# Second dense attention: GpSimd takes three of eleven gate multiplies, and extra unread matmuls stand in front of some scores

## The edit

The three-block multiplies of the tiles 2, 5 and 8 of each second pass go from VectorE to GpSimd, with a signal of their own (PG). Whoever waited for the multiply of such a tile (TensorE's products with the values, and ScalarE before it writes the same SGM buffer again) waits for the signal of the engine that does it. And in front of the scores of some tiles TensorE computes products of the identity with itself, read as bf16, into a bank that the scores then overwrite: with the 22 steps of a pair numbered from 0, four at step 12 (tile 1 of the second pass), one each at the steps 9, 11, 13, 14 and 15, and in the first pair one each at the steps 0 to 8 too. Nothing reads them.

```diff
--- before.py
+++ after.py
@@ -330,6 +330,8 @@
                 HEADS = [sig(f"heads_in{i if first else i + 2}") for i in range(2)]
                 MOUT = sig("max_out")
                 MIN = [sig("max_in0"), sig("max_in1")]
+                PG = sig("pool_gated")
+                BY_POOL = (2, 5, 8)
                 W = (wq, wk)
                 BB = (bq, bk)
                 NX = len(wq)
@@ -461,6 +463,12 @@
 
                     return ps != p % 2
 
+                def gated_to(e, p, last):
+
+                    e.wait_ge(DG, (p, max(t for t in range(last + 1) if t not in BY_POOL)))
+                    if last >= BY_POOL[0]:
+                        e.wait_ge(PG, (p, max(t for t in BY_POOL if t <= last)))
+
                 def rows_in(e, p):
 
                     e.wait_ge(HEADS[p // 4 % 2], p // 4)
@@ -512,6 +520,11 @@
                         return e.op.matmul(PS[:, bk, :], Kx[p // 4 % 2][lo:lo + rows, j, kb * 128:kb * 128 + 128],
                                            Qx[p // 4 % 2][lo:lo + rows, j, hf * 512:hf * 512 + 512], start=True,
                                            stop=True)
+
+                    def unread(bk):
+                        ones = ident[:].bitcast(BF16)
+                        e.op.matmul(PS[:, bk, :].rearrange("p (a n) -> p a n", a=2), ones[:, 0:128],
+                                    ones.unsqueeze(1).broadcast_to([128, 2, 256]), start=True, stop=True)
 
                     def one(what, *i):
                         nonlocal n, ring
@@ -574,6 +587,10 @@
                             rows_in(e, p)
                             if gated(p, ps):
                                 e.wait_ge(ONES, ("ones", p // 4 % 2))
+                            at = 11 * ps + t
+                            for _ in range(4 if at == 12 else 1 if at in (9, 11, 13, 14, 15) or at < 9 and p == 0
+                                           else 0):
+                                unread(bk)
                             for x in range(nu):
                                 y = u0 + x
                                 last = score(bk + x, p, y // 4, y % 2, y // 2 % 2, KG if gated(p, ps) else KS)
@@ -586,7 +603,7 @@
                             if first:
                                 e.wait_ge(PW, (p, kb, 1, 1))
                             else:
-                                e.wait_ge(DG, (p, (4 * kb + 3) // 3))
+                                gated_to(e, p, (4 * kb + 3) // 3)
                             if kb == 0:
                                 take(e, PVB, ("pv", p), (AC if first else DV, ("os", p)))
                             for side in range(2):
@@ -670,7 +687,7 @@
                                 x = 11 * p + t
                                 dst = SGM[x % 3][:, 0:nu, :]
                                 if x > 2:
-                                    e.wait_ge(DG, ((x - 3) // 11, (x - 3) % 11))
+                                    e.wait_ge(PG if (x - 3) % 11 in BY_POOL else DG, ((x - 3) // 11, (x - 3) % 11))
                             else:
                                 dst = P[:, u0:u0 + nu, :]
                                 if p:
@@ -823,7 +840,7 @@
                             if mate(p) is not None:
                                 for side in range(2):
                                     maxima(mate(p), k, 1 - side)
-                        elif what == "tile" and i[1]:
+                        elif what == "tile" and i[1] and i[2] not in BY_POOL:
                             p, ps, t = i
                             u0, nu = TILES[t]
                             o = P[:, u0:u0 + nu, :]
@@ -897,7 +914,13 @@
                         return e.op
 
                     def one(what, *i):
-                        if what == "bias":
+                        if what == "tile" and i[1] and i[2] in BY_POOL:
+                            p, ps, t = i
+                            o = P[:, 3 * t:3 * t + 3, :]
+                            e.wait_ge(AC, (what, *i))
+                            e.op.tensor_tensor(o, o, SGM[(11 * p + t) % 3][:, 0:3, :], ALU.mult).then_inc(
+                                *PG.up((p, t)))
+                        elif what == "bias":
                             loaded(e)
                             e.wait_ge(DV, ("xn", 7))
                             e.op.tensor_tensor(X[:], X[:], bc3(row[:]), ALU.add).then_inc(*PO.up("bias"))
```

## What the kernel has to compute

```python
q = _split_heads(x @ Wq.T + bq)
k = _split_heads(x @ Wk.T + bk)
v = _split_heads(x @ Wv.T + bv)
scale = HEAD_DIM ** 0.5
scores = jnp.einsum('bhqd,bhkd->bhqk', q, k) / scale
scores = jax.nn.sigmoid(scores - mu) * jnp.exp(scores)
scores = scores / jnp.sum(scores, axis=-1, keepdims=True)
out = jnp.einsum('bhqk,bhkd->bhqd', scores, v)
```

## Baseline

| what | value |
|---|---|
| median of three runs | 3956.5 us |
| the profiled execution's own time | 3955.51 us |
| its span in the profile | 3953.4 us |
| gate multiplies on VectorE (L831), first to last start | 1111.7 to 2149.9 us |
| 1700 to 1900 us: ScalarE busy | 189.18 of 200 us |
| 1700 to 1900 us: TensorE (PE) busy, granted clock | 153.48 of 200 us, 0.84 |
| 1700 to 1900 us: VectorE (DVE) busy | 118.99 of 200 us |
| 1700 to 1900 us: GpSimd (POOL) busy | 7.05 of 200 us |

### One profiled run, no edit

One profiled execution on the slowest core, in us unless ns is written; L12 is line 12 of the kernel. 1 busy time (PEld: TensorE's weight loads), 2 busy tenths in 40 slices (PEclk: granted clock), 3 DMA queues, 4 the chain that ended last, 5 costly groups with the idle time before them and its releaser, 6 DMA issues. The chain is left out here.

```text
span 3953.4 us, 53230 instructions
## 1 busy us (share of the span) xinstructions
PE 3285.9 (83%) x19900; PEld 1438.2 (36%) x19900; DVE 2653.6 (67%) x4256; ACT 2497.0 (63%) x4197; POOL 1411.1 (36%) x1418
## 2 busy tenths in 40 slices
PE   7999999999977777777777898889887999677776
PEld 4665222222211111111111566456654466323333
DVE  5236899999666656666566677467766423478887
ACT  2212777778889989899897676367643423325554
POOL 0530782010110120010000898189820443408886
PEclk9999999999978888888888999999998999888887
DMA  4121231110111000110000111011102021480001
GB/s 138 39 71 48 56 52 34 22 30 18 31 37 17 17 17 17 20 28 1 17 1 13 29 37 37 20 29 37 37 26 67 28 70 42 63 101 0 1 18 26
DMA packets 139703, 137.32 MB, mean 35 GB/s; under 512 B 41864, under 2 KB 104372, under 8 KB 139444
## 3 DMA queue, kind: packets, MB, share of 16 engines
q1 hardware_dynamic: 130420, 115.94, 13.5%
q0 software_dynamic: 8192, 16.79, 1.8%
q10 hardware_dynamic: 832, 1.18, 0.2%
HBM read 64.90 MB, written 33.82 MB: 25 GB/s over the span
## 5 line engine op out<-in xcount | busy, mean ns | idle before, releaser
L512 PE MATMUL PS<-t 50*128 50x512 bf16 (+2 forms) x3072 | 784.0, 429 | 288.1 <-ACT t L680 241.8
L680 ACT ACTIVATE t<-PS 128x1536 f32<-128x1536 f32 (+1 forms) x704 | 931.5, 1442 | 80.7 <-PE PS L512 74.5
L831 DVE TENSOR_TENSOR t<-t 128x1536 f32<-128x1536 f32 (+1 forms) x352 | 580.0, 1718 | 113.2 <-ACT t L680 113.1
L738 DVE TENSOR_REDUCE t<-PS 128x1 f32<-128x1024 f32 x512 | 603.0, 1219 | 46.2 <-PE PS L504 39.6
L660 ACT ACTIVATE t<-PS 128x512 f32<-128x512 f32 x1024 | 529.7, 607 | 128.8 <-PE PS L512 128.1
L597 PE MATMUL PS<-t 128*9 128x512 f32 x4096 | 574.9, 635 | 3.7 <-DVE t L831 1.5
L512 PEld LDWEIGHTS PS<-t 50*128 50x128 bf16 (+2 forms) x3072 | 156.2, 97 | 1063.2 <-ACT t L680 692.2
L1992 POOL TENSOR_TENSOR t<-t 128x512 f32<-128x512 f32 x128 | 159.9, 1270 | 561.9 <-ACT t L1854 560.5
L504 PE MATMUL PS<-t 48*128 48x512 bf16 x1024 | 339.7, 388 | 8.0 <-DVE t L738 5.4
L1312 POOL DMA_INDIRECT scr<-t x128 | 126.5, 988 | 300.4 <-DVE t L1303 137.1
L1881 ACT ACTIVATE t<-PS,t 128x128 f32<-128x128 f32 x512 | 179.9, 379 | 23.9 <-DVE t L1953 23.9
(11 more groups left out here) (382 smaller groups left out, 6155.4 us busy)
## 6 DMA issues: line engine op xcount, KB each, us to landing
t<-scr SPq DMA_DIRECT2D x384, 64.0 KB
t<-t SPq DMA_DIRECT2D x128, 128.0 KB, 2.3
scr<-t SPq DMA_DIRECT2D x96, 128.0 KB, 1.8
t<-t SPq DMA_DIRECT2D x16, 512.0 KB, 11.6
scr<-t SPq DMA_DIRECT2D x2, 2560.0 KB
t<-scr SPq DMA_DIRECT2D x16, 320.0 KB, 4.0
scr<-t SPq DMA_DIRECT2D x16, 320.0 KB, 2.7
t<-t SPq DMA_DIRECT2D x68, 32.0 KB, 2.0
```

The costliest lines, as they stand in the source:

```text
L512: return e.op.matmul(PS[:, bk, :], Kx[p // 4 % 2][lo:lo + rows, j, kb * 128:kb * 128 + 128], Qx[p // 4 % 2][lo:lo + rows, j, hf * 512:hf * ...
L680: e.op.activation(dst, PS[:, bk:bk + nu, :], ACT.Sigmoid if gated(p, ps) else ACT.Exp, scale=S8).then_inc(*(AC if ps else PW).up((what, *i)))
L738: e.op.tensor_reduce(MX[p % 2][:, side, qc:qc + 1], PS[:, b0:b0 + 2, :].rearrange("p a n -> p (a n)"), AX, ALU.max).then_inc(*DV.up(("max" ...
L831: e.op.tensor_tensor(o, o, SGM[(11 * p + t) % 3][:, 0:nu, :], ALU.mult).then_inc(*DG.up((p, t)))
```

## Timing with the edit

Slower: a run takes 3.4% more time than it did.

The changed kernel takes 4094.8 us (median, 4092.31 to 4099.33) and the kernel before 3957.2 us in the same session: a ratio of 1.0345, with 1.0327 to 1.0363 as the 95% interval. It is slower by 138 us.

The account below looks back on a forecast made before the run. The prediction took ScalarE to bound the stage. It summed 3956.5 - 55 (wait for scores) + 192 (stands for GpSimd) = 4093 us, taken as 4085 us because stalls let VectorE drain, with a range of 4000 to 4165 us.

Parts of the forecast that it names:

- Two terms: In the stage: 55 us won from ScalarE's wait for scores, and 192 us lost by ScalarE standing for GpSimd.
- that term: Second pass, shared SGM buffer: ScalarE stands some 3 us for GpSimd's multiply, twice per pair, 192 us in all.
- slowed for most of its time: GpSimd beside VectorE's multiplies in the second pass: 2.3 times as long, so a multiply takes about 6 us.
- The estimate of 3.45 us for GpSimd alone: GpSimd's multiply of 1536 columns without VectorE beside it: 3.45 us, estimated from 1.15 us for 512 columns.
- taking work from VectorE shortens nothing by itself: In the stage: VectorE waits for ScalarE more than ScalarE's 74.5 us for scores, so relieving VectorE alone saves nothing.
- at the higher clock 55 us of ScalarE's wait goes: Unread products in the second pass: most of ScalarE's 2.3 us wait per pair goes, 74 us at most, put at 55.

## Afterwards

### Why the prediction was right, and where its steps were wrong

- The direction and the size of the total came out: 4085 us was forecast and 4094.8 us measured. Two terms were mis-sized in opposite ways, by about 60 and 55 us, and that the sum came so close is luck.
- The main cause of the loss is that GpSimd and VectorE block each other at their multiplies, and ScalarE waits for a buffer meanwhile. It was named beforehand, and the runs show it. GpSimd's multiply of tile 2 (and 5) must end before ScalarE may write tile 5 (and 8) into the same buffer, and GpSimd and VectorE hold each other up. With VectorE's multiplies cut to 16 of 512 columns, GpSimd's took 3.46 us instead of a median of 4.97 us, and the kernel took 3961.7 us instead of 4094.8 us: 133 us, nearly the whole loss. With GpSimd's cut to 16 columns, and VectorE's whole, it took 3930.2 us. So neither engine's multiplies cost this time alone. With the unread products taken out and the multiplies left on GpSimd it still took 4079.6 us.
- The size of that term was too high. I had put a contended multiply at about 6 us and ScalarE's stand at 3 us twice per pair, 192 us in all. It took 4.97 us (mean 4.63 us), ScalarE stood for GpSimd 63 times, 1.44 us on average and 1.9 us at most, and its idle and busy time rose by 110.5 + 19.9 = 130 us. Part of that was not in the prediction: waits for VectorE grew from 3.5 to 22.3 us. I had taken GpSimd as slowed for most of its time, in the ratio of 2.66 to 1.15 us that its subtraction of 512 columns showed in the kernel before. What the longer multiply shows is not a ratio but a wait: 2.66 - 1.15 = 1.5 us there, and 4.97 - 3.46 = 1.5 us here. Added to 3.45 us it would have given 4.95 us. In three of the 96 multiplies the wait was 2.25 us (5.71 us in all). The estimate of 3.45 us for GpSimd alone was right (3.46 us).
- The step "taking work from VectorE shortens nothing by itself" was wrong in effect. VectorE's total idle time was larger than ScalarE's, but in the second pass its pace of 1.67 us a tile is slower than ScalarE's 1.36 us, and three buffers hide that for six tiles only. With GpSimd's multiplies all but removed, the stage was 41 us shorter than with all eleven on VectorE and the same unread products; 10 us of that is ScalarE's wait for VectorE, and 21 us its wait for scores.
- The step "at the higher clock 55 us of ScalarE's wait goes" failed. In the changed kernel ScalarE waits 75.8 us for scores against 74.5 us before. The products did raise the granted clock when they alone were added, from 0.84 to 0.91 of full speed over 980 us, and the kernel then took 3968.8 us, 1.0022 of before (1.0009 to 1.0035): of the 74.5 us of waits for scores only 6 us went, and ScalarE waited 8 us more for VectorE instead. An unread product also takes its own time in front of the scores, 0.4 to 0.6 us, and ScalarE then stood 0.3 us for them. In the full change the clock was 0.83, for ScalarE's stands seem to leave TensorE idle: with the multiplies on GpSimd and no unread products it was 0.77, so the products gave back about what the stands took. At 2057 us TensorE had waited 1.23 us for ScalarE, and three scores took 1.03 us, as in the slow stretches of before (the granted clock's lower level, 1.2 GHz), against 0.60 us at the higher one (2.4 GHz):

```profile
2057.65 1.03 PE L520 MATMUL PS<-t 48*128 48x512 bf16 x3 [1.23 <-ACT t L697]
```

- The mutual blocking was in the trace of before: beside VectorE's multiplies GpSimd's subtraction took 2.66 us instead of 1.15 us, and five of VectorE's multiplies took 10.24 us instead of about 8 us. The Trainium skill says the same (SBUF — State Buffer, section "SBUF: two separate sides"): the port pair shared by VectorE and GpSimd is an exclusive lock, which a VectorE operation with two SBUF inputs takes against a GpSimd operation that reads SBUF, and the other "fully blocks". The traces agree: with VectorE's multiplies cut to 16 columns, one of 0.21 us stood until GpSimd's ended at 1917.01 us, and in the changed kernel an addition with one operand in PSUM took 0.68 us during a multiply of GpSimd, as without one.
- GpSimd alone took 3.46 us for 1536 columns. The Trainium skill (GPSIMD Engine Reference, section 3.1) gives 4497 ns for a tensor_tensor add of 2048 fp32 columns; an estimate by columns from that page is 3.37 us for 1536. The trace agrees within 3%.

### What to carry to other kernels

Before moving a part of VectorE's two-operand work to GpSimd, look in the trace for a stretch where both already work on SBUF operands, and take from there how much longer the instructions of both became, as a time to add and not as a factor; then follow the buffer rotation, since in a ring of three the producer stands for as long as the helper's multiply exceeds the two tiles between. Compare engines by their pace within the phase and not by their idle totals over the stage: two waits that hide one another (here for scores at a low clock, and for VectorE) bring little when only one is removed. The same two changes would have paid had GpSimd's part been nearly free (3930.2 us with 16 of its 512 columns), which it was in none of the kernels that compute the whole result.

### What the runs showed of the hardware beyond what was expected

- The blocking is by whole instructions. GpSimd's multiply first stands while VectorE multiplies, mostly for about 1.5 us (4.97 us in all), then runs its 3.46 us, and VectorE's next one stands for that time: two of them took 6.08 us instead of 3.4 us. In three cases GpSimd stood 2.25 us, longer than the 1.7 us of one VectorE multiply: one was recorded from 1384.34 us on and took 5.71 us, and VectorE's two multiplies begun at 1383.31 us both ended first, at 1386.72 us. So VectorE was busy 95 us more with 96 multiplies fewer.
- A wait costs ScalarE a little more than its own length: an activation that stands between two waits takes 1.45 us, while in a run they overlap and follow each other every 1.34 to 1.36 us.
- The unread products added to the loss rather than easing it: with them the changed kernel's ratio is 1.0345 (1.0327 to 1.0363), without them 1.0300 (1.0272 to 1.0328), though the granted clock from 1120 to 2100 us was 0.83 with them and 0.77 without. The intervals just touch. The stage was 12 us longer with them, in one profile each, and there ScalarE's waits for scores are 11 us longer (76.3 against 64.9 us over all its activations of this line), its waits for GpSimd 5 us shorter. The products' own time in front of the scores, seen in its waits of 0.3 us, is one part of it; how large a part is open.
- A kernel with a buffer of its own for each of GpSimd's tiles was not tried, so what the loss would be without the shared buffer is open.
